# Grouped convolution: one 128-row product per shift, or two 64-row array tiles with half of the zero columns left out

## The chip, the cores and the metric

One core of one Trainium2 chip runs the kernel. The metric is device time in microseconds (us); each time below that is called a median is the median of three runs. TensorE multiplies (a weight load and a matmul are separate instructions), VectorE, ScalarE and GpSimd work on tiles in SBUF, and SyncE only issues DMAs here. Nearly every matmul is written in float32 or in two float32r parts, and a float32 product is executed as two pairs of weight load and matmul.

## The reference

The input x has 32 batches of 64 rows by 1024 columns. The part that matters is the third step, a grouped one-dimensional convolution over the 1024 columns: 64 input rows and 64 output rows in four groups of 16, nine taps, padding four on each side.

```python
x = x + attn(cond(x, ...), bv_q, bv_k, bv_v)      # conditional 1x1 mix, causal attention over 64 rows
# cond2:
out = lax.conv_general_dilated(x, weight, window_strides=(1,), padding=[(4, 4)],
                               dimension_numbers=('NCH', 'OIH', 'NCH'), feature_group_count=4)
out = out + einsum('nd,od->no', c, c_weight)[:, :, None] + bias[None, :, None]
# ffn: 64 experts of rank 8, 16 chosen by a router
x = x + ffn(out, A_w, B_w, Wq_w, keys)
```

## The kernel before, in words

The 32 batches are taken in 16 pairs (one batch on partitions 0 to 63, the other on 64 to 127). A software pipeline of three stages runs over them: in each step, attention works on pair n (argument `a`), the convolution on pair n-1 (`c`) and the expert layer on pair n-2 (`f`). Every engine runs its own written-out order of calls in its `step(a, c, f)`; the middle is a hardware loop of five iterations with two steps each. Semaphores with constant or counted values tie the engines together. No planner reorders anything.

TensorE's order in a step is: `y_product(a)` (L886), `z_product(f)` (L949, L950, L962, with the router's two small products L954 and L957 between), `scores(a)` (L898), `conv(c, 0, G)` (L931, batch 0 of the pair), `m_product(a)` (L906), `turn(f)` (four transposes, L970), `conv(c, G, 2 * G)` (L931, batch 1), `attn_x(a)` (L917), and `out_product(f, 0)`, `out_product(f, 1)` (L981, L982, L986). In the first step that has a convolution, both batches come behind `attn_x`.

The 1024 columns are kept as eight phases of 128 positions. For the convolution, `xg` holds on its 128 partitions the 16 rows of one group times the eight input phases, with one further position (129 in all). One group g of batch j is two products that add up in `ps_c[j]`: the stationary operand is `xg[:, j, g, k:k + M]` for the shift k = 0 and 1, the moving operand is the 128 columns (eight output phases of 16 rows) of `toep_sb[:, g, k, :]`, which holds the taps as a banded matrix. Input phases 0 to 3 (partitions 0 to 63) reach all output phases with shift 0 and only the last four with shift 1; for input phases 4 to 7 it is the other way round. So one half of the columns of one half of the rows is zero in each of the two products.

SyncE fills `xg` in `regroup(c)` (L308): eight DMAs for a pair, one for each batch and group, each from 16 partitions of `x1_sb` to 128 partitions of `xg`. TensorE waits for the semaphore `xg_in[jg]` of each. In SyncE's order, `regroup(c)` follows the store of the last result half (L314), four small weight loads (L289) and one load of x (L279); behind it come the bias load (L296) and the next store. It waits for `residual(c)` on VectorE (`x1_rdy`) and for the convolution of the pair before (`c_mm`).

VectorE's order in a step is: the final sum of the pair before (L789), `residual(c)` (L781), `y_out(a)` (L655), the router (L674 to L711), `masked(a)` (L722 to L730), `conv_out(c, 0)` (L739), `m_low(a)` (L750), `zt_low(f)` (L758), `conv_out(c, 1)` (L739), `attn_out(a)` (L769), `final(f, 0)` (L789). `conv_out` adds the bias to one bank of `ps_c` and writes `c_sb`. ScalarE's `conv_high(c)` (L559) and GpSimd's `conv_low(c)` (L446) split `c_sb` into two parts for `z_product` of the next step.

Of the kernel before, what the change touches and what calls it, by code (L numbers as in the profile page):

```python
# [30 lines left out]
ALU = mybir.AluOpType  # L31
# [3 lines left out]
B, S, D = 32, 64, 1024  # L35
P = 128
PAIRS = B // 2
H, HD = 4, 256
Q = 8
M = D // Q  # L40
HM = HD // Q
NK = 8
G, GC = 4, 16
# [4 lines left out]
NT = NB // P  # L48
ZW = (NB + RD) // 2
XW = 132  # L50
SCALING = 2.0
LOWEST = -3.0e38
FILL = (6, 4)
# [19 lines left out]
def adaln_attn_ffn_kernel(nc, x, pack_p, pack_m, bv, toep, a_t, b_t, out):  # L73
    ctx = ExitStack()
    with ctx:
        def sb(name, shape, dt=F32):
            return ctx.enter_context(nc.sbuf_tensor(name, shape, dt))

        def ps(name, shape):
            return ctx.enter_context(nc.psum_tensor(name, shape, F32))  # L80

        def sem(name):
            return ctx.enter_context(nc.semaphore(name))
# [16 lines left out]
        a_lo = sb("a_lo", [P, Q, NB + RD], F32R)  # L100
        b_hi = sb("b_hi", [P, NT, D], F32R)
        b_lo = sb("b_lo", [P, NT, D], F32R)
        toep_sb = sb("toep_sb", [P, G, 2, P])
        vb = sb("vb", [P, H, HD])
        qk = sb("qk", [P, 2 * H])

# [16 lines left out]
        x_sb = [sb(f"x_sb{i}", [P, H, HD]) for i in range(2)]  # L123
        x1_sb = [sb(f"x1_sb{i}", [P, Q, XW]) for i in range(2)]
        wt_sb = [sb(f"wt_sb{i}", [P, P]) for i in range(2)]
# [13 lines left out]
        r_sb = sb("r_sb", [P, H, HD])  # L139
        xg = sb("xg", [P, 2, G, XW])  # L140
        c_sb = sb("c_sb", [P, Q, P])
# [16 lines left out]
        ps_y = [ps(f"ps_y{i}", [P, 512]) for i in range(2)]  # L158
        ps_c = [ps(f"ps_c{i}", [P, 512]) for i in range(2)]
        ps_z = [ps(f"ps_z{i}", [P, 512]) for i in range(2)]  # L160
# [45 lines left out]
        xg_in = [sem(f"xg_in{jg}") for jg in range(2 * G)]  # L206
        c_mm = sem("c_mm")
        c_rdy = sem("c_rdy")
        chi_rdy = sem("chi_rdy")
        clo_rdy = sem("clo_rdy")  # L210
        z_mm = sem("z_mm")
# [17 lines left out]
        def wait(eng, s, value):  # L229

            if not (isinstance(value, int) and value <= 0):
                eng.wait_ge(s, value)


        def number(pair):
            return pair[0] * 2 + pair[1]

        def is_first(pair):
            return pair is not None and isinstance(pair[0], int) and number(pair) == 0

        def is_second(pair):
            return pair is not None and isinstance(pair[0], int) and number(pair) == 1

        def is_last(pair):
            return pair is not None and isinstance(pair[0], int) and number(pair) == PAIRS - 1
# [6 lines left out]
        def y_banks(pair):  # L252

            return (ps_z[0], ps_z[1]) if is_second(pair) else (ps_y[0], ps_y[1])

        def run(eng, step):


            step((0, 0), None, None)
            step((0, 1), (0, 0), None)  # L260
            step((1, 0), (0, 1), (0, 0))
            step((1, 1), (1, 0), (0, 1))
            with eng.Fori(1, PAIRS // 2 - 1) as i:
                step((i + 1, 0), (i, 1), (i, 0))
                step((i + 1, 1), (i + 1, 0), (i, 1))
            last = PAIRS // 2 - 1
            step(None, (last, 1), (last, 0))
            step(None, None, (last, 1))
# [5 lines left out]
        def _(sp):  # L274
# [25 lines left out]
            def regroup(pair):  # L300

                n, par = number(pair), pair[1]
                wait(sp, x1_rdy, n * 2 + 2)
                wait(sp, c_mm, n * 2)
                for j in range(2):
                    for g in range(G):
                        lo = j * S + g * GC
                        sp.dma_start(xg[:, j, g, 0:M + 1],  # L308
                                     x1_sb[par][lo:lo + GC, :, 0:M + 1]).then_inc(xg_in[j * G + g], 16)

            def store(pair, j):
                n = number(pair)
# [13 lines left out]
            for form, dst, done, acts, steps in ((0, wt_sb, wt_in, 4, 9), (1, wn_sb, wn_in, 5, 10)):  # L326
                sp.wait_ge(cond_act, acts)
                sp.wait_ge(cond_dve, steps)
                for b in range(4):
                    par, lo = b // 2, (b % 2) * S  # L330
# [45 lines left out]
            last = PAIRS // 2 - 1  # L376
# [206 lines left out]
        def _(dve):  # L583
# [82 lines left out]
            def router(a, f):  # L666
# [22 lines left out]
                else:  # L689
# [11 lines left out]
                wait(dve, route, at(9))  # L701
                nc.vector.tensor_scalar(gate[:, 1, :], gate[:, 0, :], gsum[:, 1:2], SCALING,
                                        ALU.mult, ALU.mult).then_inc(gate_rdy, 1)
# [28 lines left out]
            def conv_out(pair, j):  # L732

                n, par = number(pair), pair[1]
                wait(dve, chi_rdy, n)
                wait(dve, clo_rdy, n)
                wait(dve, c_mm, n * 2 + 1 + j)
                bias = bias_bc[par][:, j, 1, :].rearrange("p (g o) -> p g o", g=G)
                nc.vector.tensor_tensor(  # L739
                    c_sb[:, :, j * S:(j + 1) * S].rearrange("p r (g o) -> p r g o", g=G),  # L740
                    ps_c[j][:].rearrange("p (g r o) -> p r g o", g=G, r=Q),
                    bias.unsqueeze(1).to_broadcast([P, Q, G, GC]), ALU.add).then_inc(c_rdy, 1)

            def m_low(pair):
                n = number(pair)
# [47 lines left out]
            def step(a, c, f):  # L793
# [24 lines left out]
                if c is not None and not is_first(c):  # L818
                    conv_out(c, 0)
# [25 lines left out]
        def _(pe):  # L845
# [16 lines left out]
                             start=True, stop=True).then_inc(bind_mm, 1)  # L862
            pe.wait_ge(cond_dve, 6)
            nc.tensor.matmul(ps_s[0:B, 0:S], att4[0:NK, 0, :], pm[0:NK, cm["bias_k"]],
                             start=True, stop=True).then_inc(cond_mm, 1)
            nc.tensor.matmul(ps_s[0:B, S:2 * S], emb, pp[:, cp["cw_t"]], start=True, stop=True).then_inc(cond_mm, 1)

            for form, bank in (("wk_t", ps_z), ("wk_n", ps_c)):
                for j in range(2):
                    at = cm[form].start + j * 512  # L870
# [35 lines left out]
                nc.tensor.matmul(ps_s[:, 0:H * S], wn_sb[par][:], attnT[:].rearrange("p h t -> p (h t)"),  # L906
                                 start=True, stop=True).then_inc(m_mm, 1)

            def attn_x(pair):
                n = number(pair)  # L910
                wait(pe, xlo_rdy, n + 1)
                wait(pe, m_rdy, n * 2 + 2)
                for h in range(H):
                    for i, (w, m) in enumerate(((m_hi, x_hi), (m_hi, x_lo), (m_lo, x_hi))):
                        if h == 0 and i == 2:
                            wait(pe, mlo_rdy, n * 2 + 2)
                        last = nc.tensor.matmul(ps_y[h // 2][:, (h % 2) * HD:(h % 2 + 1) * HD], w[:, h, :],  # L917
                                                m[:, h, :], start=(i == 0), stop=(i == 2))
                    if h % 2:
                        last.then_inc(ax_mm, 1)  # L920

            def conv(pair, first, end):

                n = number(pair)
                for jg in range(first, end):
                    j, g = jg // G, jg % G
                    wait(pe, xg_in[jg], n * 16 + 16)
                    if g == 0:
                        wait(pe, c_rdy, n * 2 - 1 + j)
                    for k in range(2):  # L930
                        last = nc.tensor.matmul(ps_c[j][:, g * P:(g + 1) * P], xg[:, j, g, k:k + M],  # L931
                                                toep_sb[:, g, k, :], start=(k == 0), stop=(k == 1))
                    if g == G - 1:
                        last.then_inc(c_mm, 1)

            def z_product(pair):

# [52 lines left out]
            def keep_busy(products):  # L990


                for _ in range(products):
                    nc.tensor.matmul(ps_t[:, 0:P], ones[:], ones[:], start=True, stop=True)

            def step(a, c, f):
                if a is not None and not is_second(a):
                    y_product(a)
                if is_first(f):
                    pe.wait_ge(split_lo_pool, 1)  # L1000
                    pe.wait_ge(split_lo, 1)
                if f is not None:
                    z_product(f)
                if is_last(f):
                    out_product((f[0], 0), 1)
                if a is not None:
                    scores(a)
                if is_first(a):
                    y_product((0, 1))
                if c is not None and not is_first(c):  # L1010
                    conv(c, 0, G)
                if is_second(a):
                    keep_busy(FILL[0])
                if a is not None:
                    m_product(a)
                if is_second(a):
                    keep_busy(FILL[1])
                if f is not None:
                    turn(f)
                if c is not None and not is_first(c):  # L1020
                    conv(c, G, 2 * G)
                if is_first(a):
                    pe.wait_ge(consts, 2)
                if a is not None:
                    attn_x(a)
                if is_first(c):
                    pe.wait_ge(toep_in, 16)
                    conv(c, 0, 2 * G)
                if is_first(f):
                    pe.wait_ge(split_lo_pool, 2)  # L1030
                    pe.wait_ge(split_lo, 2)
                if f is not None:
                    out_product(f, 0)
                if f is not None and (a is not None or is_last(f)):
                    out_product(f, 1)

            run(pe, step)


# [64 lines left out]
```

## Time and profile before

| | |
|---|---|
| median of three runs | 395.39 us (395.23 to 395.44) |
| span of the profiled execution | 393.2 us |
| TensorE matmuls busy | 365.4 us, 93% |
| TensorE weight loads busy | 335.1 us, 85% |
| VectorE busy | 236.9 us, 60% |
| GpSimd busy | 132.3 us, 34% |
| ScalarE busy | 90.4 us, 23% |
| DMA queue of SyncE and the rest, share of 16 engines | 32.3% |
| DMA issues to `xg` | 128, of 64.5 KB each, 2.5 us from issue to landing |

The span goes from the first to the last instruction of the profiled execution; the median is taken over the timed runs and holds some 2.2 us more than that span. Matmuls are pipelined, so the busy time of a group counts overlapping ones once, and the mean duration of one (some 280 ns) is longer than the distance between two. The distance is read from the chain of waits, in which each piece lasts until the next begins.

### The profile page before, as it was taken

To read this page: it belongs to the slowest core of one execution; us is meant where nothing else is said; L and a number is where in the kernel's file an instruction comes from. 1 tells how busy PE (TensorE), PEld (TensorE's weight loads), DVE (VectorE), ACT (ScalarE), POOL (GpSimd) and SP (SyncE) were. 2 spreads that over 40 slices of the span, in tenths; PEclk is the share of its full clock that TensorE was granted. 3 is DMA by queue.
4 is the path that set the end of the run, shared out by engine and by line. 5 is a ranking of instruction groups with operands and counts; after the bars stand their busy time and mean duration, and the time that the engine had idled before them with its cause. 6 is when DMAs were issued, how large, how long until landed. Compare 5 with 4: busy or idle time off the path is not lost.

```text
span 393.2 us, 7368 instructions
## 1 busy us (share of the span) xinstructions
PE 365.4 (93%) x2554; PEld 335.1 (85%) x2554; DVE 236.9 (60%) x588; ACT 90.4 (23%) x173; POOL 132.3 (34%) x93
## 2 busy tenths in 40 slices
PE   2974794999999999999999999999999999999995
PEld 1464784999998989898999999898989999998884
DVE  0778789547384655566574847555565648374542
ACT  4224420304031221313040302222130404021200
POOL 6567166241404224242424042332424240412010
PEclk9999698799999999999999999999999999999999
DMA  8359141042232414150423324141514132321302
GB/s 291 151 167 320 31 107 22 13 136 49 83 88 72 111 67 114 40 132 22 138 43 108 61 70 108 68 112 40 137 32 130 35 128 48 83 29 58 52 28 80
DMA packets 33886, 35.43 MB, mean 90 GB/s; under 512 B 8336, under 2 KB 26928, under 8 KB 33584
## 3 DMA queue, kind: packets, MB, share of 16 engines
q1 hardware_dynamic: 33824, 34.96, 32.3%
q10 hardware_dynamic: 48, 0.29, 0.3%
q8 instruction: 8, 0.13, 0.1%
q14 instruction: 6, 0.05, 0.0%
HBM read 17.19 MB, written 9.45 MB: 68 GB/s over the span
## 4 chain that ended last, share of the span: by engine, by line
PE 84%; DVE 11%; issue 2%; DMA 1%; ACT 1%; POOL 0%; DVEq 0%; POOLq 0%; ACTq 0%
PE ps_c L931 13%; PE ps_z L986 8%; PE ps_z L982 8%; PE ps_z L981 8%; PE ps_z L949 8%; PE ps_z L950 7%; PE ps_z L962 7%; PE ps_s L898 6%; PE ps_y L886 6%; PE ps_y L917 6%; DVE bm L663 2%; PE ps_s L906 2%; PE ps_t L970 2%; PE ps_t L957 1%; DMA pp<-in_pack_p 1%
## 5 line engine op out<-in xcount | busy, mean ns | idle before, releaser
L446 POOL TENSOR_TENSOR c_lo<-c_sb,c_hi 128x1024 fp32r<-128x1024 f32 x16 | 38.4, 2402 | 159.5 <-ACT c_hi L559 159.5
L949 PE MATMUL ps_z<-a_hi,c_hi 128*128 128x264 f32 x240 | 64.5, 301 | 0.3 <-ACT c_hi L559 0.3
L931 PE MATMUL ps_c<-toep_sb,xg 128*128 128x128 f32 x512 | 63.7, 279 | 0.0
L931 PEld LDWEIGHTS ps_c<-toep_sb,xg 128*128 128x128 f32 x512 | 61.2, 196 | 0.0
L950 PE MATMUL ps_z<-a_lo,c_hi 128*128 128x264 f32 x240 | 60.6, 284 | 0.0
L789 DVE TENSOR_TENSOR o_sb<-ps_z,x_sb 128x512 f32<-128x512 f32 x32 | 22.1, 692 | 62.4 <-PE ps_z L986 62.4
L432 POOL TENSOR_TENSOR kT<-yT,qk 128x512 f32<-128x512 f32 x32 | 34.7, 1104 | 72.5 <-DVE yT L655 72.5
L981 PE MATMUL ps_z<-b_hi,zt_hi 128*128 128x512 f32 x128 | 50.5, 394 | 0.8 <-ACT zt_hi L552 0.8
L982 PE MATMUL ps_z<-b_lo,zt_hi 128*128 128x512 f32 x128 | 50.6, 395 | 0.0
L949 PEld LDWEIGHTS ps_z<-a_hi,c_hi 128*128 128x128 f32 x240 | 45.2, 188 | 1.6 <-issue 0.5
L950 PEld LDWEIGHTS ps_z<-a_lo,c_hi 128*128 128x128 f32 x240 | 45.3, 189 | 0.0
L440 POOL TENSOR_TENSOR x_lo<-x_sb,x_hi 128x1024 fp32r<-128x1024 f32 x16 | 38.2, 2388 | 2.9 <-ACT x_hi L512 2.9
L986 PE MATMUL ps_z<-b_hi,zt_lo 128*128 128x512 f32 x128 | 35.1, 395 | 0.0
L962 PE MATMUL ps_z<-a_hi,c_lo 128*128 128x264 f32 x240 | 34.1, 284 | 0.2 <-POOL c_lo L446 0.2
L886 PEld LDWEIGHTS ps_y<-wt_sb,x_sb 128*128 128x128 f32 x240 | 30.6, 201 | 2.9 <-issue 1.8
L674 DVE COPY rs<-ps_t 128x64 f32<-128x64 f32 x16 | 3.6, 224 | 48.8 <-PE ps_t L957 48.8
L898 PE MATMUL ps_s<-yT,kT 128*128 128x128 f32 x256 | 31.4, 276 | 1.6 <-POOL kT L432 1.6
L519 ACT ACTIVATE q_sb<-ps_z 128x16 f32<-128x16 f32 x15 | 2.7, 183 | 126.4 <-PE ps_z L962 126.4
L898 PEld LDWEIGHTS ps_s<-yT,kT 128*128 128x128 f32 x256 | 30.1, 192 | 1.9 <-POOL kT L432 1.8
L962 PEld LDWEIGHTS ps_z<-a_hi,c_lo 128*128 128x128 f32 x240 | 31.1, 188 | 0.4 <-POOL c_lo L446 0.4
L886 PE MATMUL ps_y<-wt_sb,x_sb 128*128 128x128 f32 x240 | 30.9, 285 | 0.2 <-DMA wt_sb<-c_sb 0.2
L981 PEld LDWEIGHTS ps_z<-b_hi,zt_hi 128*128 128x128 f32 x128 | 24.1, 188 | 5.9 <-DVE o_sb L789 1.0
(140 smaller groups left out, 573.4 us busy)
## 6 DMA issues: line engine op xcount, KB each, us to landing
xg<-x_sb SPq DMA_DIRECT2D x128, 64.5 KB, 2.5
x_sb<-in_x SPq DMA_DIRECT2D x16, 512.0 KB, 3.6
out<-o_sb SPq DMA_DIRECT2D x32, 256.0 KB, 2.0
a_raw<-in_a_t SPq DMA_DIRECT2D x1, 2112.0 KB, 10.4
bias_bc<-bias_d SPq DMA_DIRECT2D x16, 128.0 KB, 2.9
b_raw<-in_b_t SPq DMA_DIRECT2D x1, 2048.0 KB, 10.0
vraw<-in_bv SPq DMA_DIRECT2D x1, 512.0 KB, 6.0
toep_sb<-in_toep SPq DMA_DIRECT2D x1, 512.0 KB, 4.1
```

The costliest lines, as they stand in the source:

```text
L432: nc.gpsimd.tensor_tensor(kT[:, tiles], yT[:, tiles], qk[:, tiles].unsqueeze(2).to_broadcast([P, 4, P]), ALU.mult).then_inc(k_rdy, 1)
L440: nc.gpsimd.tensor_tensor(x_lo[:], x_sb[par][:], x_hi[:].bitcast(F32), ALU.subtract).then_inc(xlo_rdy, 1)
L446: nc.gpsimd.tensor_tensor(c_lo[:], c_sb[:], c_hi[:].bitcast(F32), ALU.subtract).then_inc(clo_rdy, 1)
L886: last = nc.tensor.matmul(y_banks(pair)[j][:, k * P:(k + 1) * P], x_sb[par][:, h, half * P:(half + 1) * P], wt_sb[par][:], start=True, sto ...
L898: last = nc.tensor.matmul(ps_s[:, h * P:(h + 1) * P], kT[:, 2 * h + k, :], yT[:, 2 * h + k, :], start=(k == 0), stop=(k == 1))
L931: last = nc.tensor.matmul(ps_c[j][:, g * P:(g + 1) * P], xg[:, j, g, k:k + M], toep_sb[:, g, k, :], start=(k == 0), stop=(k == 1))
L949: nc.tensor.matmul(bank, c_hi[:, q, :], a_hi[:, q, cols], start=(q == 0), stop=False)
L950: nc.tensor.matmul(bank, c_hi[:, q, :], a_lo[:, q, cols], start=False, stop=False)
L962: last = nc.tensor.matmul(bank, c_lo[:, q, :], a_hi[:, q, cols], start=False, stop=(q == Q - 1))
L981: nc.tensor.matmul(ps_z[j][:], zt_hi[:, k, :], b_hi[:, k, cols], start=(k == 0), stop=False)
L982: nc.tensor.matmul(ps_z[j][:], zt_hi[:, k, :], b_lo[:, k, cols], start=False, stop=False)
L986: last = nc.tensor.matmul(ps_z[j][:], zt_lo[:, k, :], b_hi[:, k, cols], start=False, stop=(k == NT - 1))
```

## The change

Each half of the partitions of `xg` becomes an array tile of 64 rows with a PSUM bank of its own. A group is now four products: for partitions 0 to 63 one of 128 columns (shift 0) and one of 64 (shift 1) into the bank `low`; for partitions 64 to 127 one of 128 columns (shift 1) and one of 64 (shift 0) into the bank `high`. `toep_sb` shrinks from 256 to 192 columns for a group. The DMA for each batch and group is cut in two, one for each half (64 partitions, four phases). VectorE first adds the bias to `low`, waits for its own write, and then adds `high`. Batch 1 uses the two banks of `ps_c`; batch 0 takes the two banks in which the attention of the same step has its `y` (already read by then), so `attn_x(a)` gets a wait for `c_rdy` of batch 0.

```diff
 def regroup(pair):
...
     for j in range(2):
         for g in range(G):
             lo = j * S + g * GC
-            sp.dma_start(xg[:, j, g, 0:M + 1],
-                         x1_sb[par][lo:lo + GC, :, 0:M + 1]).then_inc(xg_in[j * G + g], 16)
+            for half in range(2):
+                sp.dma_start(xg[half * HALF:(half + 1) * HALF, j, g, 0:M + 1],
+                             x1_sb[par][lo:lo + GC, 4 * half:4 * half + 4, 0:M + 1]
+                             ).then_inc(xg_in[j * G + g], 16)
...
+def conv_banks(pair, j):
+    if j == 1:
+        return ps_c[0], ps_c[1]
+    return (ps_z[0], ps_z[1]) if is_first(pair) else (ps_y[0], ps_y[1])
...
 def conv_out(pair, j):
...
     wait(dve, c_mm, n * 2 + 1 + j)
+    low, high = conv_banks(pair, j)
     bias = bias_bc[par][:, j, 1, :].rearrange("p (g o) -> p g o", g=G)
+    dst = c_sb[:, :, j * S:(j + 1) * S].rearrange("p r (g o) -> p r g o", g=G)
     nc.vector.tensor_tensor(
-        c_sb[:, :, j * S:(j + 1) * S].rearrange("p r (g o) -> p r g o", g=G),
-        ps_c[j][:].rearrange("p (g r o) -> p r g o", g=G, r=Q),
-        bias.unsqueeze(1).to_broadcast([P, Q, G, GC]), ALU.add).then_inc(c_rdy, 1)
+        dst, low[:].rearrange("p (g r o) -> p r g o", g=G, r=Q),
+        bias.unsqueeze(1).to_broadcast([P, Q, G, GC]), ALU.add).then_inc(c_half, 1)
+    wait(dve, c_half, n * 2 + 1 + j)
+    nc.vector.tensor_tensor(
+        dst, high[:].rearrange("p (g r o) -> p r g o", g=G, r=Q),
+        dst, ALU.add).then_inc(c_rdy, 1)
...
-def attn_x(pair):
+def attn_x(pair, c):
     n = number(pair)
+    if c is not None and not is_first(c):
+        wait(pe, c_rdy, number(c) * 2 + 1)
...
-def conv(pair, first, end):
-    n = number(pair)
-    for jg in range(first, end):
-        j, g = jg // G, jg % G
-        wait(pe, xg_in[jg], n * 16 + 16)
-        if g == 0:
-            wait(pe, c_rdy, n * 2 - 1 + j)
-        for k in range(2):
-            last = nc.tensor.matmul(ps_c[j][:, g * P:(g + 1) * P], xg[:, j, g, k:k + M],
-                                    toep_sb[:, g, k, :], start=(k == 0), stop=(k == 1))
-        if g == G - 1:
-            last.then_inc(c_mm, 1)
+def conv(pair, j):
+    n = number(pair)
+    low, high = conv_banks(pair, j)
+    if j == 1:
+        wait(pe, c_rdy, n * 2)
+    for g in range(G):
+        wait(pe, xg_in[j * G + g], n * 32 + 32)
+        top, end = slice(0, HALF), slice(HALF, P)
+        at = g * P
+        nc.tensor.matmul(low[:, at:at + P], xg[top, j, g, 0:M], toep_sb[top, g, 0:P],
+                         start=True, stop=False)
+        nc.tensor.matmul(high[:, at:at + P], xg[end, j, g, 1:1 + M], toep_sb[end, g, 0:P],
+                         start=True, stop=False)
+        nc.tensor.matmul(low[:, at + HALF:at + P], xg[top, j, g, 1:1 + M],
+                         toep_sb[top, g, P:TW], start=False, stop=True)
+        last = nc.tensor.matmul(high[:, at:at + HALF], xg[end, j, g, 0:M],
+                                toep_sb[end, g, P:TW], start=False, stop=True)
+    last.then_inc(c_mm, 1)
```

The calls in TensorE's `step` become `conv(c, 0)` and `conv(c, 1)` at the same two places. The host packs the banded matrix to match: `toep` goes from `[P, G, 2, P]` to `[P, G, TW]` with `TW = 192`.

## Rows read from the trace of the kernel before

**Rows 1.** The page: busy shares, then the chain that ended last, by engine and line.
```profile
PE 365.4 (93%) x2554; PEld 335.1 (85%) x2554; DVE 236.9 (60%) x588; ACT 90.4 (23%) x173; POOL 132.3 (34%) x93
...
PE 84%; DVE 11%; issue 2%; DMA 1%; ACT 1%; POOL 0%; DVEq 0%; POOLq 0%; ACTq 0%
PE ps_c L931 13%; PE ps_z L986 8%; PE ps_z L982 8%; PE ps_z L981 8%; PE ps_z L949 8%; PE ps_z L950 7%; PE ps_z L962 7%; PE ps_s L898 6%; PE ps_y L886 6%; PE ps_y L917 6%; DVE bm L663 2%; PE ps_s L906 2%; PE ps_t L970 2%; PE ps_t L957 1%; DMA pp<-in_pack_p 1%
```

**Rows 2.** One stretch: us, busy us PE, PEld, DVE, ACT, POOL; clock, DMA share, GB/s.
```profile
171.50:193.00 21.50, 21.50 (x160) 20.11 (x159) 12.94 (x35) 4.83 (x10) 6.66 (x5) 1.00 0.32 82
```

**Rows 3.** Chain of waits in order of time (start, us, what): the convolution's stretch.
```profile
176.41 1.79 PE ps_c L931 x16
178.19 0.43 PE ps_s L906 x2
...
179.07 1.79 PE ps_c L931 x16
180.85 1.43 PE ps_y L917 x12
```

**Rows 4.** Timeline of SyncE's queue, same pair (start, us, engine, line, operation).
```profile
167.90 1.24 SPq L289 DMA_DIRECT2D wt_sb<-agg_t  x2
...
171.25 5.10 SPq L308 DMA_DIRECT2D xg<-x_sb  x8
```

**Rows 5.** Line 308, one pair: ns of one issue (min/median/max), us to landing.
```profile
L308 SPq DMA_DIRECT2D xg<-x_sb x8: 591/598/608, 171.2 to 175.7; - x8
...
DMA to landing us min/median/max: 2.4/2.6/3.8
```

**Rows 6.** Lines 331 and 296: durations of one issue on the same queue.
```profile
L331 SPq DMA_DIRECT2D wt_sb<-c_sb x4: 522/532/697, 15.5 to 17.4; - x4
...
L296 SPq DMA_DIRECT2D bias_bc<-bias_d x16: 333/345/462, 18.0 to 332.3; - x16
```

**Rows 7.** Timeline of TensorE's matmuls around the 16-row product of line 957.
```profile
150.56 0.28 PE L950 MATMUL ps_z<-a_lo,c_hi 128*128 128x264 f32 x1
150.78 0.43 PE L957 MATMUL ps_t<-pm,qT_sb 16*128 16x64 f32 x2
151.14 0.39 PE L949 MATMUL ps_z<-a_hi,c_hi 128*128 128x264 f32 x1
```

**Rows 8.** Lines 957 and 931: duration of one weight load, 16 and 128 rows.
```profile
L957 PEld LDWEIGHTS ps_t<-pm,qT_sb x2: 181/182/184, 150.8 to 150.9; 16*128 16x128 f32 x2
...
L931 PEld LDWEIGHTS ps_c<-toep_sb,xg x16: 191/192/192, 176.1 to 177.8; 128*128 128x128 f32 x16
```

**Rows 9.** Timeline of VectorE, same pair as Rows 3.
```profile
178.39 0.68 DVE L739 TENSOR_TENSOR c_sb<-ps_c,bias_bc 128x512 f32<-128x512 f32 x1
179.48 0.88 DVE L750 TENSOR_TENSOR m_lo<-ps_s,m_hi 64x256 fp32r<-64x256 f32 x2 [0.41 <-ACT m_hi L545]
...
181.00 0.69 DVE L739 TENSOR_TENSOR c_sb<-ps_c,bias_bc 128x512 f32<-128x512 f32 x1
181.68 1.66 DVE L769 SCALAR_TENSOR_TENSOR r_sb<-ps_y,cvec,vb 128x256 f32<-128x256 f32 x4
```

**Rows 10.** Chain, first pair; then SyncE's queue and the chain, last two pairs.
```profile
49.54 1.29 DVE c_sb L739 x2
...
340.46 5.05 SPq L308 DMA_DIRECT2D xg<-x_sb  x8
361.98 5.81 SPq L308 DMA_DIRECT2D xg<-x_sb  x8
...
348.57 1.79 PE ps_c L931 x16
...
370.88 0.23 PE ps_z L981
```

**Rows 11.** Busy by stretches with the granted clock: around two idle times.
```profile
66.00:70.00 4.00, 1.99 (x7) 1.74 (x8) 3.08 (x9) 0.74 (x2) 0.00 (x0) 0.51 0.00 0
382.00:384.20 2.20, 1.42 (x10) 0.98 (x8) 0.83 (x3) 0.60 (x1) 0.00 (x0) 1.00 0.00 0
```

More of the change, by code:

```diff
@@ L50 @@
 XW = 132
+HALF = P // 2
+TW = P + HALF
 SCALING = 2.0
@@ L102, in adaln_attn_ffn_kernel @@
         b_lo = sb("b_lo", [P, NT, D], F32R)
-        toep_sb = sb("toep_sb", [P, G, 2, P])
+        toep_sb = sb("toep_sb", [P, G, TW])
         vb = sb("vb", [P, H, HD])
@@ L208, in adaln_attn_ffn_kernel @@
         c_rdy = sem("c_rdy")
+        c_half = sem("c_half")
         chi_rdy = sem("chi_rdy")
@@ L1010, in step @@
                 if c is not None and not is_first(c):
-                    conv(c, 0, G)
+                    conv(c, 0)
                 if is_second(a):
@@ L1020, in step @@
                 if c is not None and not is_first(c):
-                    conv(c, G, 2 * G)
+                    conv(c, 1)
                 if is_first(a):
@@ L1024, in step @@
                 if a is not None:
-                    attn_x(a)
+                    attn_x(a, c)
                 if is_first(c):
                     pe.wait_ge(toep_in, 16)
-                    conv(c, 0, 2 * G)
+                    conv(c, 0)
+                    conv(c, 1)
                 if is_first(f):
@@ L1057 @@
     w = inp["L0_cond2_weight"].reshape(G, GC, GC, TAPS)
-    toep = np.zeros((GC, Q, G, 2, Q, GC), w.dtype)
+    toep = np.zeros((2, GC, Q // 2, G, Q + Q // 2, GC), w.dtype)
     for q in range(Q):
         p = q + PAD if q < PAD else q - PAD
+        half = q // 4
         for k in range(2):
@@ L1064 @@
                 if 0 <= tap < TAPS:
-                    toep[:, q, :, k, r, :] = w[:, :, :, tap].transpose(2, 0, 1)
+                    at = r if k == half else Q + r % 4
+                    toep[half, :, q % 4, :, at, :] = w[:, :, :, tap].transpose(2, 0, 1)
     small = {
@@ L1091 @@
         "bv": inp["L0_attn_bv_v"].reshape(H, HM, Q).transpose(0, 2, 1).reshape(1, D),
-        "toep": toep.reshape(P, G, 2, P),
+        "toep": toep.reshape(P, G, TW),
         "a_t": np.concatenate([inp["L0_ffn_A_w"].T, inp["L0_ffn_Wq_w"].T], 1).reshape(M, Q, NB + RD),
```

## The prediction

> **What bounds the kernel now.** First the page's shares and its chain: TensorE is busy 93% and holds 84% of the chain; the convolution's line 931 alone is 13% of it [rows 1]. Then the stretch of one pair: in 21.50 us TensorE is busy for 21.50, VectorE for 12.94, at a granted clock of 1.00 (2.4 GHz) [rows 2]. So in the steady part nothing but TensorE sets the time, and 1 us saved or added in a pair counts in full. Then the chain in order of time: a batch's convolution takes 1.79 us (176.41 and 179.07); between the two lie `m_product` and `turn`, 0.88 us (178.19 to 179.07); `attn_x` follows at 180.85 [rows 3]. 16 instructions in 1.79 us are 0.112 us each, so a group (4 of them) takes 0.447 us.
>
> Last the queue that feeds it. SyncE issues the eight DMAs into `xg` from 171.25 on, after the weight loads that began at 167.90 [rows 4]; one issue takes 0.598 us and lands after 2.6 us at the median (2.4 to 3.8) [rows 5]. (5.10 - 8 x 0.598)/7 leaves 0.045 us between two, so they follow each other every 0.643 us. The first lands 2.5 us before the convolution starts, the last at 171.25 + 7 x 0.643 + 2.5 = 178.25, while its group is needed at 179.07 + 3 x 0.447 = 180.41. The queue is 2.2 us ahead: hidden now, but not by much.
>
> **The change part by part.** I count from the first issue into `xg` as zero: the convolution starts at 5.16, `attn_x` at 9.60 [rows 3, 4].
>
> *The DMAs.* Sixteen issues take the place of eight, with the same bytes in all and the same 516-byte pieces. The nearest rows for the price: an issue with 64 destination rows between two SBUF tiles with different partition counts takes 0.532 us (line 331), so 0.577 with the gap; the present one with 128 rows takes 0.643 [rows 5, 6]. The cheapest issue of the queue, a plain one, takes 0.345, so 0.390 [rows 6]. The piece is neither plain nor long; I take 0.60 for the distance, and keep 0.390 and 0.643 as ends. A group needs both its DMAs, so the last group of batch 1 needs the sixteenth: issued at 15 x 0.60 = 9.0, landed 2.5 later at 11.5. That is 1.9 us after `attn_x` begins today, where the last landing was 2.2 us early.
>
> *The products of a group.* Now eight pairs of load and matmul instead of four, the matmuls with 512 + 256 columns for the two tiles in place of 512. I find no row of two row tiles at work, so bounds: if both tiles run wholly beside each other, each has its 4 loads, and with 0.112 for one the group stays at 0.45; if only the streamed columns counted (192 for 256), 0.447 x 0.75 = 0.335; if nothing overlaps and each load keeps its price, 8 x 0.112 = 0.89. A 16-row load takes 182 ns against 192 for 128 rows [rows 8], so fewer rows make a load hardly cheaper; that speaks against 0.335. I take 0.45, and 0.89 is a rival.
>
> *Entering and leaving the 64-row form.* The router's product with 16 rows shows it: the last full product before it ends at 150.84, the next after it at 151.14 + 0.39 = 151.53 [rows 7]. Those 0.69 us hold one product of 0.12 and two loads of 0.112; the rest, 0.35, is two changes of form, 0.18 each. There are four a pair (0.7 us). In the forecast those of batch 0 and the entry of batch 1 fall into time in which TensorE waits for DMAs anyway; only the last, 0.18, is on the path. Bounds: nothing (the 16-row product may have waited for its input), and 0.25.
>
> *The path of one steady pair.* Batch 0: start 5.16 + 0.18, four groups, end about 7.2 (its last DMA, the eighth, lands at 7 x 0.60 + 2.5 = 6.7, so no stall). Then 0.88 and two changes: 8.4. Batch 1 could end at 10.2, but waits for the sixteenth DMA: 11.5 + 0.45 + 0.18 = 12.13, against 9.60. So +2.53. The next pair's issues hang on the store behind `out_product`, which moves by the same amount, so it repeats and doesn't heal.
>
> *VectorE.* A second sum for each batch: 0.69 us [rows 9] plus some 0.05 for the wait on its own write, 1.5 us a pair on an engine busy 12.94 of 21.50. Behind batch 0's second sum are queued `m_low` (would end near 180.9 instead of 180.36) and `zt_low`; `attn_x`, which wants `m_low` for its third product, starts at 183.4 then. Behind batch 1's are queued `attn_out`, needed only by `y_product` some 5.6 us after `attn_x`, and ScalarE's `c_hi`, GpSimd's `c_lo`, which end over 3 us before `z_product` asks. Nothing in a steady pair; if the DMA stall went, `m_low` would be the next to be late, by about 0.2 us. In the first pair these sums stand on the chain themselves (1.29 us for two [rows 10]), and four instead of two cost 1.4. The new wait of `attn_x` for batch 0's sum is met 3 us before.
>
> *The clock.* While batch 1 waits, TensorE works 0.45 of every 1.2 us for some 3 us. The clock was at its lower level (0.51, 1.2 GHz) after an idle time of 5 us, and full in a stretch with 0.8 us idle in 2.2 [rows 11]. I take no fall; if it fell for the 1.43 us of `attn_x`, up to 1.4 us a pair or 17 us in all would be added.
>
> **The sum.** Pairs 2 to 13 (12 of them) have the queue in that order: 12 x 2.53 = 30.4. Pair 14 has no loads ahead in the queue: its issues start at 340.46, 8.1 us before its convolution [rows 10], the sixteenth lands in time, four changes cost 0.7. Pair 15 starts at 361.98 and had gone on to `out_product` at 370.88 [rows 10]: now 361.98 + 12.13 = 374.11, +3.2. Pair 1 waits for VectorE and has its batch 1 at the low clock: two changes, 0.4. Pair 0: 1.4 + two changes = 1.7. Together 36.4. On the span of 393.2 that is 429.6; the median of the runs is 2.2 above the span, so 431.8.
>
> **The skill beside it.** No row here shows two tiles loading at once. The Trainium skill (TensorEngine Tiling (Array Packing), Key Properties) says that different tiles can load weights and multiply in parallel; by it the group stays at 0.45 and the sum at 431.8. Against it stands the Trainium skill's TensorE: Matmul & The Clock Gate, LDWEIGHTS (loading the stationary operand): the time of a load goes by its columns and not by its rows, which the 182 against 192 ns bear out; if one load path serves both tiles, that rule gives the rival next.
>
> **Rivals.**
> *A. The loads are done one after the other* (0.89 a group). For it: the load price hardly depends on rows, and all loads seen here are in line; against it: nothing seen here tests two tiles. Then TensorE is late by itself: 8 groups x 0.447 = 3.6 and four changes 0.7, +4.3 a pair, and the sixteenth DMA is in time (12.8 needed, 11.5 landed). 13 pairs (2 to 14) x 4.3 = 55.9, pair 15 4.1, pair 0 5.3, pair 1 0.7: 66.0, so 461.4.
> *B. A half issue costs like a plain one* (0.390), tiles in parallel. The last lands at 8.35 and nobody waits. Four changes 0.7 x 13 = 9.4, pair 15 0.7, pairs 0 and 1 2.1: 12.2, so 407.6. Against it: no issue between tiles of different partition counts is near that price.
> *C. The other side: cheap issues, and a group bound by its streamed columns* (0.335), with the changes of form hidden. 8 x 0.111 = 0.89 gained a pair, x 13 = 11.6, pair 15 0.2, pair 1 0.5, pair 0 loses 0.5: -11.8, so 383.6. It decides from an issue distance of 0.393 us down: then the sixteenth DMA lands (15 x 0.393 + 2.5 = 8.4) when the shorter batch 1 would want it. With changes of 0.18 the same case gives back all but about 1 us: 395.
>
> **Chances.** Forecast 0.52, A 0.33, B 0.09, C 0.05 (faster 0.03, without change 0.02), something else that is slower 0.01. That the time falls within 0.2% of before is about what measurement can't tell apart. Faster by more 0.04 (a little for what I don't see), same 0.02, slower 0.94. The forecast's own range: distances 0.577 and 0.643 and landings of 2.0 to 2.6 give 421 to 443. Over all cases, 8 in 10 and A included: 416 to 468.
>
> **What would show it.** SyncE's timeline: sixteen issues in 9 to 10 us (under 6.5: rival B or C). The waits of line 931's successor: TensorE idle before batch 1's groups, released by DMAs into `xg`, about 3 us a pair, none in batch 0. The chain: DMA `xg` pieces in it. Batch 0's four groups in 1.8 us say parallel loads; 3.6 us and no idle in batch 1 say A. Around each batch a gap of 0.18. VectorE up by some 23 us in all, not on the chain but in pair 0. A pair of 24.0 us for 21.5; under 22.5 the forecast is wrong.

## The result and the profile after

| | before | after |
|---|---|---|
| median | 395.41 us (395.23 to 397.22, 4 runs) | 449.05 us (447.34 to 452.41, 4 runs) |
| span of the profiled execution | 393.2 us | 445.6 us (its own time 447.34) |
| ratio | | 1.132 (95% interval 1.128 to 1.136) |

The changed kernel is 13% slower. The forecast was 431.8 us with a range of 416 to 468, and slower with a chance of 0.94. Direction and mechanism came as forecast; the size fell short by 17 us.

The page of the changed kernel, with its busy shares, its slices with TensorE's granted clock (tenths), and the chain that ended last:

```profile
PE 395.2 (89%) x3066; PEld 350.5 (79%) x3066; DVE 259.6 (58%) x620; ACT 90.6 (20%) x173; POOL 132.2 (30%) x93
...
PEclk9987896999989999899999899999999899999899
...
PE 36%; SPq 35%; DVE 9%; DMA 6%; issue 6%; ACT 0%; DVEq 0%
```

Against [rows 1] TensorE's share of the chain fell from 84% to 36%, and SyncE's queue, which was not on it, holds 35%, the landings 6%. The 8s in the clock's row inside the steady part have no counterpart before. Next, who waited for whom on TensorE (in total, times, longest):

```profile
PE ps_c L950 <- DMA xg<-x_sb: 19.9, 39, 1.4
...
PE ps_y L950 <- DMA xg<-x_sb: 0.7, 2, 0.5
```

`ps_c` is batch 1 and `ps_y` is batch 0 in the steady part: nearly all of the waiting is in batch 1, three times a pair (39 = 13 x 3; in the pair below 0.23, 0.62 and 0.61 us). In batch 0 only the last group is held up, by so little that the view hardly lists it: it starts at 198.08, and the eighth DMA, issued at 196.01, lands 2.0 us later. The queue of one pair, as the timeline has it, and the statistics of its issues in that pair:

```profile
188.20 1.24 SPq L298 DMA_DIRECT2D wt_sb<-agg_t  x2
189.55 1.18 SPq L298 DMA_DIRECT2D wn_sb<-agg_n  x2
190.98 0.37 SPq L288 DMA_DIRECT2D x_sb<-in_x  x1
191.54 10.17 SPq L318 DMA_DIRECT2D xg<-x_sb  x16
...
L318 SPq DMA_DIRECT2D xg<-x_sb x16: 587/594/607, 191.5 to 201.1; - x16
```

A half DMA costs the queue 0.594 us, a whole one cost 0.598 [rows 5]: half of the rows, the same price. Sixteen take 10.17 us for 5.10 [rows 4]. The chain at that place:

```profile
200.48 0.59 SPq L318
201.08 0.04 issue
201.12 2.02 DMA xg<-x_sb
203.14 0.04 issue
203.18 0.37 PE ps_c L950
...
203.84 1.61 PE ps_y L935 x12
205.46 0.23 PE ps_z L1005
```

The first line is the fifteenth issue. The sixteenth begins at 201.12 (the last start in the statistics above), and from there the chain follows its DMA. It lands at 203.14, 11.60 us after the first issue; its group and the passage to `attn_x` take 0.70; `attn_x` begins 12.30 us after the first issue instead of 9.60 [rows 3, 4], and itself lasts 1.61 us instead of 1.43 [rows 3] because its first product is the first in the 128-row form again. Last, two pairs (stretch, busy us of PE, PEld, DVE, ACT, POOL, granted clock, DMA share, GB/s), and a stretch inside the first of them:

```profile
165.61:191.54 25.93, 24.44 (x190) 21.84 (x189) 14.49 (x37) 4.79 (x10) 6.70 (x5) 0.93 0.25 68
...
178.41:181.78 3.37, 3.37 (x14) 2.99 (x13) 2.59 (x6) 2.01 (x2) 1.24 (x1) 0.51 0.11 32
...
266.57:290.94 24.37, 22.89 (x190) 20.52 (x189) 14.41 (x37) 4.80 (x10) 6.71 (x5) 1.00 0.26 73
```

A pair at the full clock takes 24.38 or 24.54 us in turn, 24.46 in the mean, for 21.52. Four of the ten pairs between 113.79 and 365.36 take 25.5 to 26.8, at a mean granted clock of 0.93 to 0.94, and one 25.0 at 1.00. In the first pair shown the clock fell to its lower level (1.2 GHz) some 0.6 us after `attn_x` began at 177.84, behind the waits of batch 1, and stayed there for 3.4 us.

**Where the 52.4 us of span went.** From the start to the first issue of pair 2: 88.55 for 85.05, +3.5. From there to the first issue of pair 14: 298.55 for 255.41, +43.1. From there to the end: 58.5 for 52.7, +5.8. Of the 43.1, 12 pairs x 2.94 = 35.3 is the longer pair at the full clock, and the other 7.8 are what single pairs take beyond that: 6.5 in the four pairs with the lower clock, 0.6 in the one of 25.0 us, and 0.7 that is spread and not assigned.

### The profile page after: what moved, and what is told of

Its sections match the earlier page's. It is cut to its first block, busy times and chain, and to the rows that moved or that the text cites. A ratio compares the mean times of both kernels' runs of the same rounds, so it can differ in the third digit from the quotient of the medians.

```text
span 445.6 us, 8549 instructions
## 1 busy us (share of the span) xinstructions
PE 395.2 (89%) x3066; PEld 350.5 (79%) x3066; DVE 259.6 (58%) x620; ACT 90.6 (20%) x173; POOL 132.2 (30%) x93
## 4 chain that ended last, share of the span: by engine, by line
PE 36%; SPq 35%; DVE 9%; DMA 6%; issue 6%; ACT 0%; DVEq 0%
SPq L318 26%; PE ps_z L1005 7%; PE ps_z L1006 7%; PE ps_z L1010 7%; PE ps_y L935 7%; SPq L298 6%; DMA xg<-x_sb 6%; PE ps_c L950 2%; DVE bm L674 2%; DVE o_sb L805 2%; SPq L288 1%; SPq L325 1%; DVE rs L704 1%; PE ps_c L954 1%; PE ps_s L922 1%
## 5 line engine op out<-in xcount | busy, mean ns | idle before, releaser
L1005 PE MATMUL ps_z<-b_hi,zt_hi 128*128 128x512 f32 x128 | 53.4, 417 | 0.8 <-ACT zt_hi L563 0.8
L1006 PE MATMUL ps_z<-b_lo,zt_hi 128*128 128x512 f32 x128 | 52.6, 411 | 0.0
L950 PE MATMUL ps_c<-toep_sb,xg 64*128 64x128 f32 x128 | 31.6, 327 | 20.0 <-DMA xg<-x_sb 19.9
L950 PEld LDWEIGHTS ps_c<-toep_sb,xg 64*128 64x128 f32 x128 | 19.7, 192 | 28.1 <-DMA xg<-x_sb 25.3
L914 PE MATMUL ps_s<-yT,kT 128*128 128x128 f32 x256 | 32.3, 281 | 1.9 <-POOL kT L443 1.9
L570 ACT ACTIVATE c_hi<-c_sb 128x1024 fp32r<-128x1024 f32 x16 | 17.0, 1060 | 73.6 <-DVE c_sb L756 73.6
L952 PE MATMUL ps_c<-toep_sb,xg 64*128 64x128 f32 x128 | 31.6, 328 | 0.0
L1005 PEld LDWEIGHTS ps_z<-b_hi,zt_hi 128*128 128x128 f32 x128 | 26.0, 203 | 6.6 <-DVE o_sb L805 1.0
## 6 DMA issues: line engine op xcount, KB each, us to landing
xg<-x_sb SPq DMA_DIRECT2D x256, 32.2 KB, 2.0
```

Source lines behind the costliest of these rows:

```text
L914: last = nc.tensor.matmul(ps_s[:, h * P:(h + 1) * P], kT[:, 2 * h + k, :], yT[:, 2 * h + k, :], start=(k == 0), stop=(k == 1))
L950: nc.tensor.matmul(low[:, at:at + P], xg[top, j, g, 0:M], toep_sb[top, g, 0:P], start=True, stop=False)
L1005: nc.tensor.matmul(ps_z[j][:], zt_hi[:, k, :], b_hi[:, k, cols], start=(k == 0), stop=False)
L1006: nc.tensor.matmul(ps_z[j][:], zt_hi[:, k, :], b_lo[:, k, cols], start=False, stop=False)
```

## The experiments

A ratio is always to the kernel before on the same chip. Its runs went from 395.32 to 399.11 us beside experiments 1 to 4, from 395.13 to 397.46 beside 5, 7, 8 and 9, and from 395.06 to 398.93 beside 6 and 10. Pair lengths come from one profiled execution of each kernel.

**1. One DMA again (e1_one_dma).**

```diff
-for half in range(2):
-    sp.dma_start(xg[half * HALF:(half + 1) * HALF, j, g, 0:M + 1],
-                 x1_sb[par][lo:lo + GC, 4 * half:4 * half + 4, 0:M + 1]).then_inc(...)
+sp.dma_start(xg[:, j, g, 0:M + 1], x1_sb[par][lo:lo + GC, :, 0:M + 1]).then_inc(...)
...
-wait(pe, xg_in[j * G + g], n * 32 + 32)
+wait(pe, xg_in[j * G + g], n * 16 + 16)
```

> The changed kernel with one DMA of 128 rows for each batch and group again, eight a pair. The rows of xg then come in the order of the kernel before, which the packed matrix doesn't match, so the convolution's values are mixed up; the instructions are those of the changed kernel. Theory (the length of SyncE's queue is the cost): no stall before batch 1; what stays is the four changes between the 128-row and the 64-row form, 0.65 us a pair by the changed kernel's timeline, and the second sums of the first pair: 14 x 0.65 + 2 = 11, so about 407 us. Rival 1 (the two tiles' products are themselves slower): 0.45 us more for a batch, over 415 us. Rival 2 (the stall has another cause, such as VectorE's second sum or the new wait for it): near 449 us.

Measured 408.02 us (407.25 to 408.36), ratio 1.027 (1.022 to 1.032). One pair:

```profile
177.52:199.87 22.35, 22.35 (x193) 20.53 (x192) 14.32 (x37) 4.86 (x11) 6.82 (x5) 1.00 0.31 79
```

TensorE is busy for the whole stretch again. Pairs take 22.35 and 22.06 in turn, 22.2 in the mean, 0.69 more than before. So 41 of the 54 us hang on the number of issues, and the array tiles with all that belongs to them cost 2.7%, where they were to save.

**2. Only the DMAs cut in two (e2_split_only).** The same edit the other way round, in the kernel before.

> The kernel before with nothing but the DMA for each batch and group cut in two (16 issues a pair, the shapes of the changed kernel; the rows of xg then come in the other order, so the values are mixed up). Theory (queue): the last piece lands at 15 x 0.635 + 2.0 = 11.6 us after the first issue, and attn_x begins 12.1 instead of 9.6 us after it: 2.5 x 12 + 3 for the last pair, plus 5 to 9 us for the lower clock behind the stall: 433 to 438 us. Rival (the array tiles are what costs): within 5 us of 395.4.

Measured 441.33 us (438.33 to 443.19), ratio 1.112 (1.104 to 1.120), 3 us above the expected range. With no array tile in it this kernel loses 11%:

```profile
PE ps_c L933 <- DMA xg<-x_sb: 24.9, 47, 1.8
```

Its steady pairs take 24.26 and 24.41 us at the full clock. The half DMA has its price without the tiles. The excess over the expected time lies in the length of a pair, which grew by 2.8 us instead of 2.5, and in the two ends of the run (2.6 us more than expected at the start, 1.5 at the end). It does not lie in slow pairs: of these it has four (25.97, 25.03, 25.42 and 25.78 us), the changed kernel has five, and they cost 4.9 us, where 5 to 9 were expected.

**3. The same sixteen DMAs, earlier (e3_regroup_first).** This one computes what the changed kernel computes.

```diff
+if c is not None:
+    regroup(c)
 if nxt is not None:
     load_weights(nxt)
     load_pair(nxt)
-if c is not None:
-    regroup(c)
```

> The changed kernel with its sixteen DMAs issued ahead of the weight loads and the load of x instead of behind them. The first issue then comes some 3.1 us earlier in a pair. Theory (what counts is when the last issue is made, not how many bytes or pieces there are): the sixteenth lands about 8.4 us on the old scale, when batch 1's last group wants it, the stall is all but gone and the time is 405 to 412 us. Rival (sixteen transfers overload the DMA engines or the loads behind them come late for the next y_product): 430 us or more.

Measured 414.79 us (412.83 to 415.70), ratio 1.043 (1.037 to 1.049), 3 us above the upper end. The queue and the waits of this kernel:

```profile
176.51 10.19 SPq L318 DMA_DIRECT2D xg<-x_sb  x16
187.00 1.23 SPq L298 DMA_DIRECT2D wt_sb<-agg_t  x2
188.33 1.18 SPq L298 DMA_DIRECT2D wn_sb<-agg_n  x2
189.77 0.37 SPq L288 DMA_DIRECT2D x_sb<-in_x  x1
...
PE ps_c L950 <- DMA xg<-x_sb: 2.5, 4, 0.8
```

The sixteen issues take as long as ever, and TensorE waits for them 2.5 us in batch 1 instead of 19.9, and 1.7 of these are in pair 15: pairs take 22.2 us as in experiment 1. The transfers are the same ones, so not their number or their load on the DMA engines made the stall, but the time at which the last issue is made. Most of the 7.4 us between the spans of this kernel and of experiment 1 are at the end: from pair 15's first issue it takes 37.6 us (clock 0.91), experiment 1 takes 32.2 (clock 1.00). There the issues wait for `residual`, so nothing can be issued earlier, and pair 15 stalls as in the changed kernel.

**4 and 5. Is the lower clock a cost of its own (e4_keep_warm, e7_warm_loop)?** Idle products ahead of the waits, first from the second pair on (the condition is then `not is_first(pair)`), and then in the hardware loop alone, as shown:

```diff
 for g in range(G):
+    if j == 1 and g > 0 and not isinstance(pair[0], int):
+        for _ in range(2):
+            nc.tensor.matmul(ps_z[0][:, 0:P], ones[0:HALF], ones[0:HALF], start=True, stop=True)
     wait(pe, xg_in[j * G + g], n * 32 + 32)
```

> The changed kernel with two idle 64-row products (float32, 128 columns, into a free bank) ahead of each wait for the DMAs of groups 1 to 3 of batch 1, from the second pair on. They fill most of the 0.61 us of idle time there. Theory (part of the loss is TensorE falling to 1.2 GHz behind the stall): every pair takes 24.4 us, the 8 to 10 us of slow stretches go, so about 440 us. Rival (the clock is not a cost of its own, or falls for another reason): 447 to 450 us, or more if the products delay the groups.

> The changed kernel with the two idle 64-row products ahead of the waits of groups 1 to 3 of batch 1, now only in the pairs of the hardware loop (3 to 12), so that the first pairs and the last two are those of the changed kernel. Theory (in the loop the lower clock behind the stall is a cost of its own, of 5 to 8 us in all): every pair of the loop takes 24.4 to 24.5 us, and the time is 441 to 444 us. Rival (the clock costs nothing beside the stall): 448 to 450 us.

Measured 449.55 us (449.05 to 450.49) and 446.35 us (445.45 to 446.72); 447.34 to 452.41 without the products. By its time the first one is the rival's. Its pairs say more: pairs 4 to 11 take 24.38 to 24.55 us, but pair 3 takes 27.53 at a clock of 0.94, and the stretch from pair 1's to pair 2's first issue takes 33.85 us where it had 30.58. In the second one, eight pairs in turn from pair 5:

```profile
166.99:191.39 24.40, 24.13 (x202) 21.79 (x201) 14.40 (x37) 4.80 (x10) 6.73 (x5) 1.00 0.26 73
240.31:264.85 24.54, 24.30 (x205) 22.07 (x204) 14.33 (x37) 4.85 (x11) 6.84 (x5) 1.00 0.29 72
```

The eight pairs 5 to 12 take 195.1 us, in the changed kernel 199.8: 4.6 us less, with no other difference in them than the idle products. But pairs 2, 3 and 4 of this execution were slow all the same (26.51, 27.12 and 25.47 us; pair 2 has no idle products). And the loop's convolutions are those of pairs 3 to 14, not 3 to 12 as expected: in pair 14, which has no stall, the idle products are a cost themselves (TensorE is busy for the whole 23.52 us, for 22.21 without them). So in these pairs the lower clock is a cost of its own, of 4.6 us by the two executions, on top of the stall. With idle products the clock fell in no pair from 4 to 14 of either kernel, and it did fall in pair 3 of both. The whole of the 7.8 us was not brought back: the ratio is 1.124 (1.121 to 1.128) for 1.132, and the expected 441 to 444 us was missed.

**6. What bounds a group (e6_narrow).** The kernel of experiment 1 with 64 instead of 128 columns in the wide products.

> The kernel of e1_one_dma with the two 128-column products of a group cut to 64 columns each (half of the outputs is left out): the same eight weight loads a group, but 128 streamed columns for each tile instead of 192. Theory (a group is bound by the four loads of each tile, 0.111 us each): a group stays at 0.445 us and the time is that of e1_one_dma within 1 us. Rival (it is bound by its columns): a group falls to 0.30 us, 8 x 0.15 = 1.2 us a pair, some 15 us less.

Measured 410.73 us (409.73 to 410.89), ratio 1.035 (1.031 to 1.039), no gain, where the rival wanted 15 us less. The steady pair is that of experiment 1:

```profile
180.00:202.35 22.35, 22.35 (x193) 20.53 (x192) 14.33 (x37) 4.86 (x11) 6.82 (x5) 1.00 0.31 79
```

The 2.7 us between the medians lie before it (first issue of pair 2 at 90.57 for 88.08). So with a third of the columns gone, a group takes as long: its columns do not bound it. What is left is the pairs of load and matmul, four in line in each tile. That the load sets the 0.11 us of such a pair, and not another fixed time in it, is the reading here; no run has fewer stationary columns and so separates the two. Two groups of batch 0, the upper tile's matmuls by their lines 948 and 952, the lower's 950 and 954:

```profile
185.59 0.27 PE L948 MATMUL ps_y<-toep_sb,xg 64*128 64x64 f32 x1
185.60 0.27 PE L950 MATMUL ps_y<-toep_sb,xg 64*128 64x64 f32 x1
185.71 0.27 PE L948 MATMUL ps_y<-toep_sb,xg 64*128 64x64 f32 x1
185.71 0.27 PE L950 MATMUL ps_y<-toep_sb,xg 64*128 64x64 f32 x1
185.82 0.27 PE L952 MATMUL ps_y<-toep_sb,xg 64*128 64x64 f32 x1
185.82 0.27 PE L954 MATMUL ps_y<-toep_sb,xg 64*128 64x64 f32 x1
185.93 0.27 PE L952 MATMUL ps_y<-toep_sb,xg 64*128 64x64 f32 x1
185.94 0.27 PE L954 MATMUL ps_y<-toep_sb,xg 64*128 64x64 f32 x1
186.04 0.27 PE L948 MATMUL ps_y<-toep_sb,xg 64*128 64x64 f32 x1
```

The two tiles start within 0.01 us of each other, and each starts the next 0.11 us later: the distance of two matmuls in the kernel before (1.79 us for 16 [rows 3]), four times a group.

**7. One tile alone (e9_top_only).** The kernel of experiment 1 without the products of partitions 64 to 127.

> The kernel of e1_one_dma with the products of the upper tile alone (partitions 64 to 127 are left out; VectorE adds the lower bank twice). Half of the loads and matmuls of the convolution are gone. Theory (the two tiles run wholly beside each other): a pair still takes 22.2 us, and the time is 407 to 409. Rival (the loads of the two tiles share one path, even in part): up to 8 x 0.22 = 1.8 us less a pair, down to 380.

Measured 409.61 us (409.48 to 410.23), ratio 1.033 (1.029 to 1.036). A pair takes 22.33 and 22.03 us, for 22.35 and 22.06. The second tile is free, its loads included: leaving out half of the convolution's instructions buys nothing back.

**8. Without the second sum (e8_one_sum).**

> The kernel of e1_one_dma without VectorE's second sum (the bank of the lower 64 rows is not added). Theory (the sum is on the path only in the first pair): 1.4 us less than e1_one_dma, some 406.5 us, and a pair still takes 22.2 us. Rival (it delays something in each pair): more than 5 us less.

Measured 407.04 us (406.46 to 408.84), ratio 1.027 (1.022 to 1.031). The pair takes 22.36 and 22.05 us, as with the sum. The 1.0 us of difference is inside the spread of the two, so the sum costs nothing in a pair, and its price in pair 0 is not measured apart.

**9. Twelve issues (e10_twelve).**

> The changed kernel with batch 0 fed by eight half DMAs and batch 1 by four whole ones, twelve issues a pair (the rows of batch 1 come in the other order, so its values are mixed up). Theory (a stall begins only where the last issue lands later than batch 1's last group wants it): the twelfth lands at 11 x 0.64 + 2.5 = 9.5 us after the first issue, its group wants it at about 9.7: no stall, 22.2 us a pair, 408 to 411 us. Rival (each further issue costs its 0.64 us in full): half of the way from 408 to 449, some 428 us.

Measured 412.07 us (409.98 to 412.36), ratio 1.037 (1.033 to 1.041), 1 us above the expected range. Pairs take 22.46 and 22.3 in turn, 22.4 against 22.2. So four issues more than eight cost 0.2 us a pair, and four more cost 2.1: an issue costs nothing until the last one is late. The starts of groups 3 and 4 of batch 0 and of groups 2 to 4 of batch 1, from the timeline:

```profile
207.16 0.33 PE L954 MATMUL ps_y<-toep_sb,xg 64*128 64x128 f32 x1
...
207.82 0.37 PE L954 MATMUL ps_y<-toep_sb,xg 64*128 64x128 f32 x1
...
209.97 0.33 PE L954 MATMUL ps_c<-toep_sb,xg 64*128 64x128 f32 x1
...
210.42 0.33 PE L954 MATMUL ps_c<-toep_sb,xg 64*128 64x128 f32 x1
...
210.86 0.34 PE L954 MATMUL ps_c<-toep_sb,xg 64*128 64x128 f32 x1
```

Batch 1, which has the twelfth DMA, runs without a gap (0.45 us from group to group). The 0.2 us are in batch 0: its last group begins 0.66 us after the one before, when the eighth half DMA lands (201.28 + 7 x 0.638 + 2.0 = 207.8).

**10. The price of a change of form, in the kernel before (e5_router_128).**

Rows 16 to 127 of `qT_sb` stay zero.

```diff
-qT_sb = sb("qT_sb", [RD, P])
+qT_sb = sb("qT_sb", [P, P])
...
-nc.tensor.matmul(ps_t[:, P:P + E], qT_sb[:], pm[0:RD, cm["keys_t"]], start=True, stop=True)
+nc.tensor.matmul(ps_t[:, P:P + E], qT_sb[:], pp[:, cp["keys_t"]], start=True, stop=True)
```

> The kernel before with the router's product of line 957 made with 128 rows: qT_sb gets 128 partitions, of which 16 to 127 stay zero, and the keys stand in the 128-row pack with zeros below. No other product of the steady part has fewer than 128 rows. Theory (each change between a form with fewer rows and the 128-row form costs TensorE 0.14 to 0.18 us of its time): 16 pairs x 0.3 to 0.35 = 5 to 5.6 us less, about 390 us. Rival (what the rows around line 957 show is the wait for its input): within 0.5 us of 395.4.

Measured 391.02 us (390.57 to 392.24), ratio 0.987 (0.984 to 0.990). The place in the timeline of [rows 7]:

```profile
171.49 0.28 PE L951 MATMUL ps_z<-a_lo,c_hi 128*128 128x264 f32 x1
171.62 0.33 PE L958 MATMUL ps_t<-pp,qT_sb 128*128 128x64 f32 x2
171.75 0.36 PE L950 MATMUL ps_z<-a_hi,c_hi 128*128 128x264 f32 x1
```

From the end of the full product before to the end of the one after it: 171.77 to 172.11, 0.34 us for the 0.69 of before. A pair takes 21.18 us (21.32 and 21.04) for 21.52, so the two changes cost 0.34 us, 0.17 each. This kernel computes the full result in 1.3% less time than the kernel before, by zeros in the unused rows of a product.

## Why the prediction was right, and where it was off

*What bounds it, and the queue.* SyncE's queue was 2 us ahead and sixteen issues put it behind: shown by experiments 1, 2 and 3 from three sides. The term was 2.53 us a pair and measured 2.94. Its parts: the distance between issues was taken as 0.60 and is 0.638 ((10.17 - 0.594)/15), so the sixteenth is made at 9.58 and not at 9.0. That a 64-row issue costs about what a 128-row one costs was the right reading of [rows 6], but I put it between the two rows, while it belongs at the upper end. The landing of a half DMA, counted from the beginning of its issue, is 2.0 and not 2.5. The two errors cancel by luck: 11.5 forecast, 11.60 measured. The last group and the passage behind it were taken as 0.63 and are 0.70, plus 0.18 more in `attn_x`, which the sum had left out. For batch 0 no stall was forecast; its last group waits 0.1 to 0.25 us for the eighth DMA, and this costs nothing here, as batch 1 waits for the sixteenth anyway.

*The group at 0.45.* In the changed kernel the first three groups of batch 0 follow each other every 0.445 us (the second matmul of each: 170.77, 171.21, 171.66). Parallel tiles and a group of four pairs of load and matmul in line were the right choice among the three values; rival A, at 461.4, fell by the 0.01 us between the tiles' starts and by experiment 7, rival C's streamed columns by experiment 6. The rule of the Trainium skill (TensorEngine Tiling (Array Packing), Key Properties), that tiles load and multiply in parallel, agrees with this trace. A load takes 182 to 188 ns with 64 rows in the pair shown of the changed kernel, and 192 with 128 rows before [rows 8]. The rule of the Trainium skill (TensorE: Matmul & The Clock Gate, LDWEIGHTS (loading the stationary operand)), that a load's time goes by its columns and not by its rows, agrees with this. So nothing could be won: a group has four loads in line before, and four in line in each tile after.

*Changes of form.* 0.18 was worked out, 0.17 measured (experiment 10, on a 16-row product); four of them would make 0.68 of the 0.69 us a pair of experiment 1. That the 64-row form has the same price is read from this agreement and from the 0.18 of `attn_x`, not from a run of its own. Rival B, 407.6 us for a queue that doesn't stall, is that kernel: 408.02.

*VectorE.* Nothing in a steady pair: shown where the queue doesn't stall (experiment 8). Its second sum takes 0.69 us as taken.

*The clock.* This is the step that failed. I took no fall and put the bound at 17 us; the clock fell in four of the ten pairs between 113.79 and 365.36, and these cost 6.5 us beyond the steady length. The fall comes in some pairs and not in others, though all have the same waits in batch 1. What decides it stays open.

*The rest.* The start was forecast at +2.1 and is +3.5, the end at +3.9 and is +5.8. The end has the stall of pair 15 and a lower clock behind it (0.94 from its first issue on, 1.00 before). The start differs by 3 us between executions of kernels that are alike there (first issue of pair 2 at 87.5 to 90.6 in experiments 1, 6, 7 and 8), so its 1.4 us can't be assigned.

Of the 16.0 us by which the span missed (52.4 for 36.4): 4.9 the pair's length, 7.8 single longer pairs (6.5 of them with the lower clock), 1.4 the start, 1.9 the end.

## What to carry to other kernels

Before splitting an operand over array tiles, count the pairs of load and matmul in line, not the columns: at 128 columns of float32 each such pair took 0.11 us here, at 64 columns too, and leaving out zero columns shortened nothing. Then count the issues on the queue that feeds it (here a half DMA had the price of a whole one), and lay the landing of the last one beside the moment at which its product wants it. And look for single products with few rows in a stream of 128-row ones: here zeros in the unused rows saved the two changes of form, 0.34 us a pair.

## What the runs showed of the hardware

- An issue between SBUF tiles of different partition counts costs SyncE 0.594 us with 64 destination rows and 0.598 with 128; the landing, counted from the beginning of the issue, falls from 2.6 to 2.0 us.
- Two 64-row tiles start their matmuls within 0.01 us of each other; without the second tile a pair takes 22.33 and 22.03 us, with it 22.35 and 22.06.
- A change between the 128-row form and a 16-row product costs 0.17 us of TensorE's time (0.34 us for the two).
- Behind idle times of 0.23, 0.62 and 0.61 us in batch 1, with 0.66 us of work between them, the granted clock fell in some pairs (to 0.51 for 3.4 us, 0.93 over the pair) and stayed at 1.00 in others.
- Issues of one queue cost nothing up to the one that lands too late: from 8 to 12 in a pair 0.2 us, from 12 to 16 2.1 us.
